# The second wave's expert choices are sorted into 13 tiles of 128 rows, and its rows go out to memory and back by indirect copies

## The chip, the cores and the metric

One core of one Trainium2 chip runs the whole program in one launch. The metric is the device time of that launch in microseconds (us). Five engines run their own instruction lists and meet at semaphores: TensorE (PE, matrix products), VectorE (DVE), ScalarE (ACT), GpSimd (POOL) and SyncE (SP), which issues the copies between memory and the on-chip buffer. All arithmetic is float32.

## The reference, cut to what matters

`x` is 8 batches of 128 tokens of 128 features. Two layers run one after the other. Each is a gated cross attention onto 77 context keys per batch (16 heads of 8) and then a gated feed-forward part. Layer 0's feed-forward part is a mixture of eight experts, two of which are chosen for each token; it is what the change touches:

```python
gate_logits = flat @ router_w                        # flat: 1024 x 128, router_w: 128 x 8
gate_probs = jax.nn.softmax(gate_logits, axis=-1)
topk_w, topk_idx = jax.lax.top_k(gate_probs, 2)
topk_w = topk_w / jnp.clip(topk_w.sum(-1, keepdims=True), EPS)
cw = jnp.zeros((T, E)).at[jnp.arange(T)[:, None], topk_idx].add(topk_w)
h = jax.nn.silu(jnp.einsum('td,edf->etf', flat, w1)) # w1: 8 x 128 x 256
y = jnp.einsum('etf,efd->etd', h, w2)                # w2: 8 x 256 x 128
out = jnp.einsum('etd,te->td', y, cw)
# the layers
x = x + tanh(g_xattn[0]) * L0_xattn(layernorm(x), ctx)
x = x + tanh(g_ffn[0])   * L0_moe(layernorm(x))
x = x + tanh(g_xattn[1]) * L1_xattn(layernorm(x), ctx, ctx)
x = x + tanh(g_ffn[1])   * L1_ffn(layernorm(x))      # weights mixed per batch from a gate over all its tokens
```

The reference computes all eight experts for every token and gives six of them the weight 0.

## The kernel before

**Waves.** The 8 batches stand as two waves of 4 batches (512 tokens). Layer 0's attention is one loop of 16 steps (batch, half of the heads). Then come the experts, then layer 1's attention (again 16 steps), then layer 1's feed-forward part with its mixed weights.

**Experts.** There are 16 expert steps, 8 for each wave. In one, TensorE makes the hidden layer `h` (`hidden`, two products with 512 columns), ScalarE applies Silu (`hidden` on ScalarE), TensorE makes `y` (`expert_out`, eight products with 128 columns), and VectorE adds it into `x`, scaled by the token's weight (`add_expert`, four instructions). The work of the second wave that must come before its experts (output product of attention, norm, router, choice of two experts) stands between the first wave's expert steps: on TensorE `turn_post0(1)` at n = 2, `post0(1)` at 3, `turn_experts(1)` at 5, `route(1)` at 6.

**Order.** Every engine's list is written out by hand, in program order, and nothing reorders it. PSUM banks are rings: `t` and `o` have two banks each, `a` and `s` one double bank each. A product waits until the bank that it takes has been read.

**Layer 1's start.** Between the last expert steps TensorE already makes the first wave's queries for layer 1 (`turn_queries(1, 0)`, `queries(1, 0)`) and the score products from which the row maxima come (`scores_for_max`), four ahead of the loop. The second wave's queries follow in loop steps 1 and 2, all 512 tokens at once.

**A step of layer 1's loop.** TensorE: `scores(i)` into ring `s`, `scores_for_max(i+4)` into ring `a`, a transpose of maxima or of outputs, `values(i-1)`. ScalarE: the exponential of the scores; it frees the one bank of ring `s` for the next step. VectorE: `maxima`, `shift_queries`, `outputs`.

**GpSimd** computes the reciprocal square roots of the norms (`inverse_root`: two instructions, the second a power), the routing weights' power (`routed`), and `add_bias`. **SyncE** loads everything at the start, later issues the twelve copies that spread layer 1's values (`vm<-vm`), and stores the output.

The helper names in the profile: line 272 is any product, line 265 any transpose, line 478 `expert_out`, line 374 `values`, line 896 Silu, line 1268 `add_expert`, line 1122 `maxima`.

## Time and profile before

| | us |
|---|---|
| median of 3 runs (lowest, highest) | 233.78 (233.71, 234.22) |
| the profiled execution | 233.75 |
| its span, first to last instruction | 231.9 |
| TensorE busy | 216.2 (93%) |
| VectorE busy | 134.4 (58%) |
| ScalarE busy | 108.5 (47%) |
| GpSimd busy | 30.8 (13%) |
| TensorE's granted clock | 0.998 of full |

TensorE is busy in nearly all slices of the span. The chain of waits followed back from the last instruction is on TensorE for 79% and on VectorE for 12%. The expert steps run from about 77 us to 142 us, layer 1's attention loop from 142.69 us to 188.7 us. A stretch's idle time of the other engines costs nothing as long as TensorE doesn't wait for them.

### The profile page before, as it was taken

What the parts mean: (1) busy time and instruction counts of PE and PEld (TensorE: products, weight loads), DVE (VectorE), ACT (ScalarE), POOL (GpSimd) and SP (SyncE); (2) the same over time, 40 slices, a digit from 0 to 9 for tenths busy, and PEclk for the clock granted to TensorE, in tenths of its full rate; (3) what the DMA queues carried; (4) which work ended last, traced back from release to release, by engine and by line L of the source; (5) the groups of instructions that cost most, each with busy time, mean ns of one, the idle gap of its engine ahead of it and who ended that gap; (6) DMA issues with size and microseconds to landing.
All of it is one profiled execution on the core that took longest, in us unless ns stands there. A gap on an engine that the chain in (4) does not pass through costs nothing.

```text
span 231.9 us, 4790 instructions
## 1 busy us (share of the span) xinstructions
PE 216.2 (93%) x1818; PEld 161.3 (70%) x1818; DVE 134.4 (58%) x441; ACT 108.5 (47%) x234; POOL 30.8 (13%) x57
## 2 busy tenths in 40 slices
PE   0799999999997999999999998999999998999894
PEld 0674666766676576868685676656667776999894
DVE  4888865666969666573852438724555255455311
ACT  4787395453552553427185243344344645003362
POOL 0702000042203312020140000400010112040000
PEclk9999999999999999999999999999999999999999
DMA  6999400000000341000000000000000000020011
GB/s 187 335 408 427 175 3 0 0 3 0 3 0 4 24 27 7 0 0 3 1 0 3 0 0 0 4 0 3 0 3 1 3 0 0 4 90 3 11 34 48
DMA packets 15165, 10.51 MB, mean 45 GB/s; under 512 B 10799, under 2 KB 13983, under 8 KB 14632
## 3 DMA queue, kind: packets, MB, share of 16 engines
q1 hardware_dynamic: 15143, 10.22, 14.1%
q8 instruction: 15, 0.25, 0.4%
q14 instruction: 7, 0.05, 0.1%
HBM read 9.37 MB, written 0.53 MB: 43 GB/s over the span
## 4 chain that ended last, share of the span: by engine, by line
PE 79%; DVE 12%; ACT 2%; DMA 2%; issue 2%; POOL 1%; SPq 0%; ACTq 0%; DVEq 0%
PE ps_s L272 19%; PE ps_a L272 16%; PE ps_o L478 11%; PE ps_o L374 10%; PE ps_t L272 8%; PE ps_t L265 7%; PE ps_o L272 4%; PE ps_t L649 3%; DMA x<-in_x 2%; DVE st L1043 1%; DVE mx L1122 1%; DVE x L1268 1%; DVE lin L1108 1%; ACT lin L865 1%; PE ps_s L278 1%
## 5 line engine op out<-in xcount | busy, mean ns | idle before, releaser
L877 ACT ACTIVATE p<-ps_s 103x768 f32<-103x768 f32 x32 | 25.9, 811 | 33.4 <-PE ps_s L272 33.4
L1122 DVE TENSOR_REDUCE mx<-ps_a 128x8 f32<-128x616 f32 x31 | 24.7, 798 | 20.2 <-PE ps_a L272 19.9
L478 PEld LDWEIGHTS ps_o<-moe,p 128*128 128x128 f32 x256 | 30.6, 192 | 5.3 <-issue 5.1
L478 PE MATMUL ps_o<-moe,p 128*128 128x128 f32 x256 | 31.3, 276 | 0.3 <-DVE x L1268 0.3
L1268 DVE SCALAR_TENSOR_TENSOR x<-ps_o,cw,x 128x128 f32<-128x128 f32 x64 | 18.0, 344 | 19.0 <-PE ps_o L478 18.9
L374 PE MATMUL ps_o<-p,vm 103*36 103x128 f32 x384 | 27.1, 277 | 0.0
L374 PEld LDWEIGHTS ps_o<-p,vm 103*36 103x36 f32 x384 | 18.9, 112 | 7.1 <-issue 6.7
L1022 ACT ACTIVATE q<-ps_o,mb 128x128 f32<-128x128 f32 x32 | 9.1, 368 | 21.5 <-PE ps_o L272 14.9
L896 ACT ACTIVATE p<-ps_s 128x1024 f32<-128x1024 f32 x8 | 8.2, 1025 | 18.7 <-PE ps_s L272 18.7
L724 POOL TENSOR_SCALAR nin<-mv 128x4 f32<-128x4 f32 (+2 forms) x14 | 3.1, 223 | 103.1 <-DVE mv L1046 96.3
L725 POOL TENSOR_TENSOR rstd<-nin,neghalf 128x4 f32<-128x4 f32 (+3 forms) x17 | 15.5, 913 | 1.4
L272 PE MATMUL ps_s<-linT,moe 128*128 128x512 f32 x32 | 15.3, 599 | 0.0
L272 PE MATMUL ps_a<-linT,moe 128*128 128x512 f32 x32 | 15.1, 595 | 0.0
L896 ACT ACTIVATE p<-ps_a 128x1024 f32<-128x1024 f32 x8 | 8.2, 1025 | 14.1 <-PE ps_a L272 14.1
L272 PE MATMUL ps_s<-q,mw 64*103 64x128 f32 x192 | 14.5, 283 | 0.0
L272 PE MATMUL ps_s<-q,kblk 64*103 64x128 f32 x192 | 14.4, 282 | 0.0
L272 PEld LDWEIGHTS ps_s<-q,kblk 64*103 64x103 f32 x192 | 11.2, 165 | 3.3 <-issue 2.7
L272 PEld LDWEIGHTS ps_s<-q,mw 64*103 64x103 f32 x192 | 11.1, 165 | 2.3 <-issue 1.8
L272 PE MATMUL ps_a<-kblk,q 64*128 64x308 f32 x64 | 11.6, 439 | 0.8 <-DVE mx L1122 0.8
L272 PE MATMUL ps_a<-mw,q 64*128 64x308 f32 x60 | 11.2, 450 | 0.8 <-DVE mx L1122 0.8
L885 ACT ACTIVATE oT<-ps_o 128x256 f32<-128x256 f32 x16 | 6.2, 384 | 10.6 <-PE ps_o L374 10.6
L792 ACT ACTIVATE linT<-ps_t 128x512 f32<-128x512 f32 (+1 forms) x12 | 6.1, 506 | 7.6 <-PE ps_t L265 7.6
(180 smaller groups left out, 355.7 us busy)
## 6 DMA issues: line engine op xcount, KB each, us to landing
tw<-in_tw SPq DMA_DIRECT2D x2, 2048.0 KB, 14.7
moe<-in_moe SPq DMA_DIRECT2D x2, 1024.0 KB, 9.0
x<-in_x SPq DMA_DIRECT2D x1, 512.0 KB, 5.3
base<-in_base SPq DMA_DIRECT2D x2, 256.0 KB, 8.1
attn<-mb_row SPq DMA_DIRECT2D x1, 512.0 KB, 3.7
out<-x SPq DMA_DIRECT2D x8, 64.0 KB, 1.5
w<-in_w SPq DMA_DIRECT2D x1, 384.0 KB, 5.8
mw<-in_ctx SPq DMA_DIRECT2D x1, 308.0 KB
```

The costliest lines, as they stand in the source:

```text
L265: ins = pe.transpose(dst, src, ident[0:n, 0:n])
L272: ins = pe.matmul(out, lhsT, rhs, start=True, stop=True)
L374: ins = pe.matmul(o[64 * r:64 * r + VW, a * TOK:(a + 1) * TOK], vm[layer][:, b, c, a, r, :], p32[0:CH, n % PRING, r, c * TOK:(c + 1) * TOK ...
L478: ins = pe.matmul(p[:, k * D:(k + 1) * D], hT[:, n % 2, c, k * TOK:(k + 1) * TOK], moe2[:, n % E0, c, :], start=(c == 0), stop=(c == CK0 - 1))
L649: ins = pe.matmul(p[:, 0:D], uT[:, b % 2, c, :], mw[:, 1, b, c * D:(c + 1) * D], start=(c == 0), stop=(c == CK1 - 1))
L725: pool.tensor_tensor(rstd[0:p, i, 0:n], nin[0:p, i, 0:n], neghalf[0:p, 0:n], ALU.pow).then_inc(sem("rstd"), 1)
L877: act.activation(p32[0:CH, n % PRING, :, :], bank(key)[0:CH, :, 0:NC * TOK], ACT.Exp).then_inc(bank_free(key), 1)
L885: act.activation(oT[:, b % 2, :], bank(key)[:, 0:HALVES * TOK], ACT.Identity).then_inc(bank_free(key), 1)
L896: act.activation(hT[:, n % 2, :, :], bank(("h", n))[:, :, :], ACT.Silu).then_inc(bank_free(("h", n)), 1)
L1022: ins = act.activation(uT[:, b % 2, c, :], bank(("u", b))[:, c * TOK:(c + 1) * TOK], ACT.Gelu_apprx_tanh, bias=mb1[:, c, b:b + 1])
L1122: dve.tensor_reduce(mx[:, b % 3, a, :].rearrange("t (r c) -> t r c", r=SIDES)[:, :, 32:32 + HG], bank(key)[:, :, 0:KEYS].rearrange("t r (h ...
L1268: ins = dve.scalar_tensor_tensor(out=x[:, b, :], in0=bank(("y", n))[:, k * D:(k + 1) * D], scalar=cw[:, w, k, e:e + 1], in1=x[:, b, :], op ...
```

## The change

The first wave's eight expert steps stay. For the second wave only experts 0 and 1 are still computed for all 512 tokens (`DENSE = 2`, `EXPERTS = 10`). For experts 2 to 7 each (token, choice) pair gets a row number, so that the rows of one expert stand together and every expert's rows begin at a multiple of 128; 13 tiles of 128 rows hold them in all cases. A choice of expert 0 or 1 gets a row behind the tiles that holds zero. The steps:

1. TensorE counts: `count_slots`, five small products with a triangular matrix and with ones over the marks `seen` of the chosen experts. VectorE turns the counts into row numbers (`place_slots`: `slot_u`) and into each tile's expert (`tile_u`), 15 instructions.
2. GpSimd writes the second wave's normed rows to `slots_in` in memory, by 8 indirect copies of 128 rows (4 batches, 2 choices).
3. SyncE reads each tile's expert into a register (`value_load`) and loads that expert's weights (256 KB) into one of twelve buffers; after 8 of these it waits for the scattered rows and loads the tiles' rows in three copies (2, 5 and 6 tiles), then 4 more weights, the 13th once the first buffer is free.
4. Per tile TensorE makes a transpose, 2 products, 2 products; ScalarE moves the transpose and applies Silu; VectorE copies the result; SyncE stores it to `slots_out`.
5. GpSimd gathers the results by 8 indirect copies in two halves (batches 4 and 5, then 6 and 7). VectorE adds them in loop steps 3 and 6 (`add_back`) and norms them one step later; TensorE makes these two halves' queries in steps 5 and 9.

Also: the second wave's output product, norm and router move to expert steps 1 to 3; the maxima of layer 1 are made three steps ahead instead of four, with their transpose ahead of them, as in layer 0; ScalarE waits in loop step 2 for all tile stores, whose source shares its buffer; layer 1's attention results are added once the bias of their own wave is in (before, of both); `moe1` and `moe2` are loaded from one array with rows of 1 KB.

```diff
+DENSE = 2
+EXPERTS = E0 + DENSE
+TILES = 2 * WB * TOK // 128 + E0 - DENSE - 1
+TBUF, TGROUPS = 12, [0, 4, 8, 12, TILES]
+TROWS = [0, 2, 7, TILES]
-AHEAD_A = [3, 4]
-TURN_M = [1, 2]
+AHEAD_A = 3
+TURN_M = 1
-MASKS_AT = [3, 5, 8, 9]
+MASKS_AT = [3, 4, 5, 6]
+Q1_BACK, Q1_MAKE = [3, 6], [5, 9]
...
# TensorE
+            def tile_turn(j):
+                if j in TROWS:
+                    pe.wait_ge(sem(f"tile_rows{TROWS.index(j)}"), 16)
+                turn(("txT", j), "t", lambda p: [(p[:, 0:128], tile_x[:, j, :], 128)])
+            def tile_hidden(j):
+                wait_read(pe, ("txT", j))
+                if j in TGROUPS:
+                    g = TGROUPS.index(j)
+                    pe.wait_ge(sem(f"tile_weights{g}"), 16 * (TGROUPS[g + 1] - j))
+                product(("th", j), "sa"[j % 2], lambda p: ... for c in range(CK0)])
+            def tile_out(j):
+                wait_read(pe, ("th", j))
...
             for n in range(EXPERTS):
-                expert_out(n)
...
+                expert_out(n, beside_expert)      # n == 1: turn_post0(1), 3: route(1), 4: count_slots()
+                if n == 1:
+                    post0(1)
                 if n + AHEAD < EXPERTS:
                     hidden(n + AHEAD)
                 if n == 2:
-                    turn_post0(1)
...
                     turn_experts(1)
+            turn_queries(1, 0)
+            idle_products(3)
+            queries(1, 0)
+            scores_for_max(1, 0)
+            scores_for_max(1, 1, "s")
+            tile_turn(0)
+            tile_turn(1)
+            scores_for_max(1, 2)
+            turn_maxima(1, 0)
+            for j in range(TILES + 1):
+                if 0 < j and j + 1 < TILES:
+                    tile_turn(j + 1)
+                if j < TILES:
+                    tile_hidden(j)
+                if j:
+                    tile_out(j - 1)
...
# GpSimd
-                if n == E0 - 1:
-                    inverse_root(("q1", 0))
...
+            pool.wait_ge(sem("slot_rows"), 1)
+            pool.wait_ge(sem("slots_cleared"), 16)
+            for pick in range(2):
+                for k in range(WB):
+                    pool.indirect_dma_start(
+                        slots_in, bass.IndirectOffsetOnAxis(slot_u[:, pick * WB + k:pick * WB + k + 1], 0),
+                        lin[:, 1, k, :], None).then_inc(sem("scattered"), 16)
+            inverse_root(("q1", 0))
+            add_bias(0)
+            pool.wait_ge(sem("tiles_stored"), 16 * TILES)
+            for half in range(2):
+                for k in range(2 * half, 2 * half + 2):
+                    for pick in range(2):
+                        if half and k % 2 and pick:
+                            inverse_root(("q1h", 0))
+                        pool.indirect_dma_start(mid[:, pick, k, :], None, slots_out, ...)
+            inverse_root(("q1h", 1))
...
# SyncE
+            for j in range(TGROUPS[2]):
+                tile_weights(j)
+            sp.wait_ge(sem("scattered"), 16 * 2 * WB)
+            for g in range(3):
+                ...
+                sp.dma_start(tile_x[:, j:j1, :], slots_in[128 * j:128 * j1, :].rearrange("(j p) d -> p j d", p=128)
+            for j in range(TGROUPS[2], TBUF):
+                tile_weights(j)
```

On TensorE, at the end of the expert steps and up to layer 1's loop, where `moe` is the experts' weights, `mw` the tile weights' buffers, `y4` the tiles' rows and `kblk1` layer 1's keys, there stands before:

```order
L478 MATMUL ps_o0<-moe,p32 128x128 x8
L272 MATMUL ps_a<-linT,moe 128x512 x2
L478 MATMUL ps_o1<-moe,p32 128x128 x8
L272 MATMUL ps_a<-kblk1,q2 128x308 x2
L272 MATMUL ps_s<-linT,moe 128x512 x2
L478 MATMUL ps_o0<-moe,p32 128x128 x8
L272 MATMUL ps_a<-kblk1,q2 128x308 x2
L265 MATMUL ps_t0<-const,mx 128x128 x2
L478 MATMUL ps_o1<-moe,p32 128x128 x8
L272 MATMUL ps_a<-kblk1,q2 128x308 x2
L272 MATMUL ps_s<-q2,kblk1 103x128 x6
```

Now, from the last dense step to the second tile:

```order
L534 MATMUL ps_o1<-moe,p32 128x128 x8
L303 MATMUL ps_t0<-const,lin 128x128 x4
L316 MATMUL ps_s<-ones 128x128 x3
L310 MATMUL ps_t1<-linT,w1 128x512
L310 MATMUL ps_t0<-linT,w1 128x512
L310 MATMUL ps_a<-kblk1,q2 128x308 x2
L310 MATMUL ps_s<-kblk1,q2 128x308 x2
L303 MATMUL ps_t1<-const,y4 128x128
L303 MATMUL ps_t0<-const,y4 128x128
L310 MATMUL ps_a<-kblk1,q2 128x308 x2
L303 MATMUL ps_t1<-const,mx 128x128 x2
L310 MATMUL ps_s<-linT,mw 128x128 x2
```

The queries and score products have moved from between the expert steps to behind the last of them, and the tiles' small products stand where steps with 512 tokens stood.

On GpSimd, from the second wave's routing power to layer 1's feed-forward part, there stands before:

```order
L730 TENSOR_TENSOR ediff<-euler,gap 128x4
L724 TENSOR_SCALAR nin<-mv 128x4
L725 TENSOR_TENSOR rstd<-nin,neghalf 128x4
L737 TENSOR_TENSOR x<-x,tgbo 128x512
L724 TENSOR_SCALAR nin<-mv 128x4
L725 TENSOR_TENSOR rstd<-nin,neghalf 128x4
L737 TENSOR_TENSOR x<-x,tgbo 128x512
```

Now the indirect copies stand among them:

```order
L860 TENSOR_TENSOR ediff<-euler,gap 128x4
L904 DMA slots_in<-lin,slot_u 2688x128 x8
L854 TENSOR_SCALAR nin<-mv 128x4
L855 TENSOR_TENSOR rstd<-nin,neghalf 128x4
L867 TENSOR_TENSOR x<-x,tgbo 128x512
L918 DMA mid<-slots_out,slot_u 128x128 x7
L854 TENSOR_SCALAR nin<-mv 128x2
L855 TENSOR_TENSOR rstd<-nin,neghalf 128x2
L918 DMA mid<-slots_out,slot_u 128x128
L854 TENSOR_SCALAR nin<-mv 128x2
L855 TENSOR_TENSOR rstd<-nin,neghalf 128x2
```

The root of the first wave's query norm now stands behind eight copies, and the root of the first gathered half behind seven.

## Rows read from the trace of the kernel before

**Rows 1.** Windows: length, busy us (instructions) of each engine, clock, DMA share, GB/s.
```profile
110.60:142.69 32.09, 32.09 (x185) 22.49 (x184) 16.71 (x63) 13.94 (x20) 3.49 (x4) 1.00 0.00 1
142.69:188.68 45.99, 45.15 (x497) 30.86 (x493) 23.23 (x65) 21.12 (x39) 4.27 (x7) 1.00 0.01 2
```

**Rows 2.** Chain of waits, expert steps: start us, length us, what.
```profile
110.75 1.72 PE ps_s L272 x4
112.47 1.78 PE ps_o L478 x16
...
119.48 0.44 PE ps_t L265 x4
```

**Rows 3.** Timeline of TensorE: start us, us, engine, line, operation, what ended a wait.
```profile
92.49 2.02 PE L478 MATMUL ps_o<-moe,p 128*128 128x128 f32 x16 [0.30 <-DVE x L1268]
...
107.91 0.95 PE L272 MATMUL ps_t<-router,linT 128*128 128x8 f32 x8
...
142.69 0.82 PE L272 MATMUL ps_s<-q,kblk 64*103 64x128 f32 x12
144.28 0.79 PE L272 MATMUL ps_a<-kblk,q 64*128 64x308 f32 x4 [0.77 <-DVE mx L1122]
...
148.50 0.91 PE L272 MATMUL ps_s<-q,kblk 64*103 64x128 f32 x12
```

**Rows 4.** Chain of waits, layer 1's loop: queries, then one step.
```profile
151.08 1.91 PE ps_t L272 x4
152.99 0.84 PE ps_s L272 x12
153.83 0.52 PE ps_a L272 x4
154.35 0.37 PE ps_t L265 x2
154.72 0.78 PE ps_o L374 x12
```

**Rows 5.** Timeline of ScalarE at the end of the expert steps.
```profile
138.61 1.28 ACT L994 ACT_TABLE_LOAD   x1
143.62 0.81 ACT L877 ACTIVATE p<-ps_s 103x768 f32<-103x768 f32 x1 [3.50 <-PE ps_s L272]
```

**Rows 6.** Groups by form: count, busy us, mean ns of one, idle us before.
```profile
L896 ACT ACTIVATE p<-ps_a 128x1024 f32<-128x1024 f32 x8 | 8.2, 1025 | 14.1 <-PE ps_a L272 14.1
L792 ACT ACTIVATE linT<-ps_t 128x512 f32<-128x512 f32 x7 | 4.2, 593 | 2.7 <-PE ps_t L265 2.7
L792 ACT ACTIVATE linT<-ps_t 128x256 f32<-128x256 f32 x5 | 1.9, 384 | 5.0 <-PE ps_t L265 5.0
L725 POOL TENSOR_TENSOR rstd<-nin,neghalf 128x2 f32<-128x2 f32 x5 | 3.5, 699 | 0.4
```

**Rows 7.** Timeline of VectorE: second wave's choice of experts, its first and last instruction; norm.
```profile
109.19 0.19 DVE L1239 TENSOR_REDUCE mm<-logit 128x4 f32<-128x32 f32 x1
...
111.65 0.16 DVE L1247 TENSOR_TENSOR gap<-mm 128x4 f32<-128x4 f32 x1
111.73 1.12 DVE L1268 SCALAR_TENSOR_TENSOR x<-ps_o,cw,x 128x128 f32<-128x128 f32 x4
...
114.45 0.86 DVE L1043 BATCH_NORM_STATS2 st<-x 128x6 f32<-128x128 f32 x4
115.35 0.38 DVE L1046 BATCH_NORM_AGGREGATE mv<-st 128x2 f32<-128x6 f32 x4
...
117.21 1.12 DVE L1108 TENSOR_SCALAR lin<-x,mv,rstd 128x128 f32<-128x128 f32 x4 [0.32 <-POOL rstd L725]
```

**Rows 8.** SyncE's copies by line: ns min/median/max of the issue; times to landing.
```profile
L683 SPq DMA_DIRECT2D vm<-vm x12: 776/858/1802, 73.8 to 85.4; - x12
```

**Rows 9.** SyncE's output stores, the same view.
```profile
L693 SPq DMA_DIRECT2D out<-x x8: 332/332/338, 218.3 to 229.6; - x8
...
DMA to landing us min/median/max: 1.5/1.5/2.8
```

More of the change, by code:

```diff
@@ L8 @@
 F32 = mybir.dt.float32
+U32 = mybir.dt.uint32
 ACT = mybir.ActivationFunctionType
@@ L326, in queries, with turn_queries_half, queries_half @@
                                         linT[:, w * WT:(w + 1) * WT])])
+            def turn_queries_half(half):
+                pe.wait_ge(sem("lin_q1"), 2 + half)
+                turn(("q1hT", half), "t",
+                     lambda p: [(p[:, k * TOK:(k + 1) * TOK], lin[:, 1, 2 * half + k, :], 128) for k in range(2)])
+            def queries_half(half):
+                wait_read(pe, ("q1hT", half))
+                for a in range(HALVES):
+                    product(("q1h", half, a), "t",
+                            lambda p: [(p[:, 0:2 * TOK], w1[:, W_Q + 128 * a:W_Q + 128 * (a + 1)],
+                                        linT[:, WT + 2 * TOK * half:WT + 2 * TOK * (half + 1)])])
             def wait_keys(layer, a, b):
@@ L336, in scores_for_max @@
                 b, a = n // HALVES, n % HALVES
-                wait_read(pe, (f"q{layer}", b // WB, a))
+                if layer and b >= WB:
+                    wait_read(pe, ("q1h", (b - WB) // 2, a))
+                else:
+                    wait_read(pe, (f"q{layer}", b // WB, a))
                 wait_keys(layer, a, b)
@@ L409, in attention @@
                         values(layer, i - LAG)
+                    if late:
+                        queries_half(Q1_MAKE.index(i))
+                        scores_for_max(layer, i + AHEAD_A)
                     beside(i)
@@ L872, in attention @@
                     if i < STEPS:
+                        if layer and i == 2:
+                            act.wait_ge(sem("tiles_stored"), 16 * TILES)
                         if n >= PRING:
@@ L975, in _ @@
             act.activation(spare[:, :], tg[:, 0:2], ACT.Silu)
-            for n in range(AHEAD):
-                hidden(n)
+            squares_post(1)
+            hidden(0)
+            hidden(1)
             for n in range(EXPERTS):
@@ L988, in _, with tile_turned @@
                         mask_keys1(MASKS_AT.index(n), h)
-                if n == E0 + 1:
-                    turned("q1T", 0)
-                if n == E0 + 2:
-                    queries(1, 0)
+            turned("q1T", 0)
+            queries(1, 0)
+            def tile_turned(j):
+                key = ("txT", j)
+                if j >= WB:
+                    wait_full(act, ("th", j - WB))
+                move(key, linT[:, WT + 128 * (j % WB):WT + 128 * (j % WB + 1)], bank(key)[:, 0:128])
+            tile_turned(0)
+            tile_turned(1)
+            for j in range(TILES):
+                if 0 < j and j + 1 < TILES:
+                    tile_turned(j + 1)
+                if j >= 2:
+                    wait_full(act, ("ty", j - 2))
+                key = ("th", j)
+                wait_full(act, key)
+                act.activation(hT[:, j % 2, :, 0:128], bank(key)[:, :, 0:128], ACT.Silu).then_inc(bank_free(key), 1)
             act.wait_ge(sem("loaded_gatec"), 16)
@@ L996, in beside_layer1 @@
             def beside_layer1(i):
-                if i == 1:
-                    turned("q1T", 1)
-                if i == 2:
-                    queries(1, 1)
+                if i in Q1_MAKE:
+                    half = Q1_MAKE.index(i)
+                    key = ("q1hT", half)
+                    move(key, linT[:, WT + 2 * TOK * half:WT + 2 * TOK * (half + 1)], bank(key)[:, 0:2 * TOK])
+                    for a in range(HALVES):
+                        key = ("q1h", half, a)
+                        move(key, q2[:, a, WT + 2 * TOK * half:WT + 2 * TOK * (half + 1)], bank(key)[:, 0:2 * TOK],
+                             scale=HD ** -0.5, bias=bias_q[:, a:a + 1])
                 for m, step in enumerate(ENDS[:LATE + 1]):
@@ L1164, in attention @@
                         outputs(layer, (i - TURN_O) // 2)
+                    if late:
+                        maxima(layer, i + AHEAD_A)
                     beside(i)
@@ new lines, in tile_done, with add_back @@
+            def tile_done(j):
+                key = ("ty", j)
+                wait_full(dve, key)
+                dve.tensor_copy(tile_y[j], bank(key)[:, 0:D]).then_inc(bank_free(key), 1)
+            def add_back(half):
+                dve.wait_ge(sem(f"gathered{half}"), 16 * 4)
+                for pick in range(2):
+                    for k in range(2 * half, 2 * half + 2):
+                        ins = dve.scalar_tensor_tensor(out=x[:, WB + k, :], in0=mid[:, pick, k, :],
+                                                       scalar=mm[:, 5 + pick, k:k + 1], in1=x[:, WB + k, :],
+                                                       op0=ALU.mult, op1=ALU.add)
+                    link(ins)
+                statistics(("q1h", half), lambda k: x[:, WB + 2 * half + k, :], 2)
@@ L1274, in queries_start, with queries_norm_half @@
+            def queries_norm_half(half):
+                normalise(("q1h", half), lambda k: lin[:, 1, 2 * half + k, :],
+                          lambda k: x[:, WB + 2 * half + k, :], 2).then_inc(sem("lin_q1"), 1)
             def queries_start(w):
@@ L1531 @@
         "router": v["L0_ffn_router_w"],
[L1532 to L1533 removed]
+        "moe": cat([v["L0_ffn_w1"], v["L0_ffn_w2"].reshape(E0, CK0, 128, D).transpose(0, 2, 1, 3).reshape(
+            E0, 128, CK0 * D)], 2),
+        "sorter": sorter,
         "gate1": v["L1_ffn_gate_w1"].T,
```

260 lines of the change are left out of this document (172 added, 88 removed).

## The prediction

> **What bounds the kernel now.** I read the windows first. In the stretch of the second wave's experts TensorE is busy for all of its 32.09 us, VectorE for 16.71, ScalarE for 13.94 and GpSimd for 3.49; in layer 1's loop TensorE is busy for 45.15 of 45.99 us [rows 1]. The clock is 1.00 in both, so a duration read in one place holds in the other. Then the chain of waits: in these stretches it runs on TensorE, one expert step being 1.72 us of hidden products and 1.78 us of output products, 3.50 us together [rows 2]. So products that are dropped there are time, for as long as nothing that is added comes late. The only large wait at the seam is 0.77 us before the score product at 144.28, for a maximum [rows 3].
>
> **Up to the second wave's experts.** Before, the eighth output product ends at 110.75 [rows 2]. The moved parts (transposes, output product, router) are the same instructions. VectorE now does the second wave's scaling ahead of its first addition, and by my walk through its list the transposes at n = 1 and n = 2 find their data 0.4 us early. The 0.30 us wait of an output product for an addition [rows 3] goes. New are: the router product, half an output step (0.89) after the transposes (0.44), against a Silu of 1.02 and a move of 0.59 on ScalarE in front of it, 0.3 to 0.45 us of wait, I take 0.45 [rows 2, 6]; `count_slots`, 10 instructions where the router's 8 took 0.79 to 0.95, about 0.9 us [rows 3]; and behind `place_slots` and `route_weights(1)` on VectorE, 22 small instructions at 0.224 us (12 took from 109.19 to 111.65, eleven starts), the fifth addition comes at 105.2 and ends at 106.3, where the seventh output product wants its bank at 106.15: 0.15 us [rows 7]. Sum: 0.45 + 0.9 + 0.15 - 0.3 = 1.2 us, so the eighth output product ends at 111.95.
>
> **Dense rest, queries, tiles.** Behind it stand one hidden (1.72) and two outputs (3.57): 117.25. Transposes 0.44; the move of 0.59 is partly filled by the idle products: 118.3. Queries 1.72: 120.0. Two score products at 0.79, two transposes 0.37, a third score product 0.72, the maxima's transposes 0.37: about 123.0 [rows 2 to 4]. A tile is two plus two products of 128 columns; eight such took 1.78 us [rows 2], 0.223 each. 13 x 4 x 0.223 = 11.6, eleven transposes at 0.11 = 1.2, and 0.3 us of the last Silu uncovered: 13.1 us. ScalarE needs per tile a move and a Silu, below 2 x 0.384 = 0.77 us [rows 6], against 1.0 us on TensorE, so TensorE sets the pace. Layer 1's first scores start at 136.1 instead of 142.69 [rows 3].
>
> **Into the loop.** The table load of 1.28 us [rows 5] was hidden by the last dense step; now it follows the last Silu (135.7) and the first exponential starts at 137.2. It holds the only bank of ring `s`, so step 1's scores wait until 138.0 (0.6 us lost; the 0.77 us wait of before goes). Step 1 is 0.84 + 0.37 + 0.52 + 0.78 = 2.5 us [rows 4]: step 2 starts at 140.5, before at 148.50 [rows 3], 8.0 us earlier.
>
> **Rest of the loop.** Before, 148.50 to 188.68 [rows 1, 3], 40.2 us. It loses the whole wave's queries (1.91 [rows 4]) and gains one more score product (0.52), two half waves of queries (each transposes 0.37, products half of 1.91 plus 0.1: 2.85 in all) and about 0.2 us of wait for ScalarE's moves at each. 40.2 - 1.9 + 0.5 + 2.85 + 0.4 = 42.05: the loop ends at 182.5, which is 6.2 us earlier. Everything behind it is unchanged.
>
> **What has to be hidden.** Let s be the time that GpSimd needs for one indirect copy. No row shows one. The nearest rows are SyncE's copies: 0.33 us for an output store [rows 9] and 0.78 to 1.80 us for the `vm` copies of many small pieces, whose twelve issues stand 1.05 us apart (73.8 to 85.4) [rows 8]. So s lies between 0.33 and 1.80; I take 1.05, since an indirect copy also goes piece by piece. Landing: 1.5 to 2.8 us from issue [rows 9], I take 2.0.
> - Out: `slot_rows` comes 11 small instructions after the counts, at 102.8. The queries' root now stands behind 8 copies. Root and its links 1.5 us (115.73 to 117.21), norm 1.12 [rows 7]: ready at 105.4 + 8s; wanted at 117.25. Slack until s = 1.48.
> - Rows: 102.8 + 8s + 2.0, plus 2.4 for issue and landing of the first two tiles' load, wanted at 121.6. Slack until s = 1.8. SyncE does 8 register loads with 8 weight loads in front, w each, from 103.7 on: slack until w = 1.9. For w there is only the copy part, 0.33 to 1.80 [rows 8, 9]; I take 1.2.
> - Back: the last tile's store has landed at 136.1 + 0.3 + 0.4 + 1.5 = 138.3. ScalarE's wait in step 2 is for 141.3: hidden. The first half's additions need 138.3 + 4s + 2.0 by 145.4 (step 3): s = 1.27. Its root stands behind 7 copies: 138.3 + 7s + 1.0 (root of two columns, 0.70 [rows 6], and links) + 0.7 (norm), wanted by step 5's transposes at 148.9: s = 1.27 again.
>
> Loads of twelve weights (3 MB) and the clearing of 1.4 MB stand where DMA share is 0.00 [rows 1] or behind all start loads; the smaller pieces of `moe` land long before 77 us. I cost these at nothing; the cover is some 40 us.
>
> **Sum.** Profiled run 233.75 (0.03 below the median of 233.78) - 6.2 = 227.55, about 227.6 us. With s beyond its points the time grows by 7 x (s - 1.27) + 8 x (s - 1.48).
>
> **Rivals.**
> 1. Copies at 1.3 to 1.8 us, as the dearest `vm` copy (1.80) [rows 8]. For: indices per row. Against: they carry one long run per row, the `vm` ones many short ones. At s = 1.55 it is 2.0 + 0.6 = 2.6 us: 230.2. Chance 0.18.
> 2. The slower side: GpSimd's copies take twice what I assume, s = 2.1, because VectorE keeps them from being made. VectorE is busy for half of this stretch [rows 1] and in it runs 11 weight and tile instructions, statistics and norms from buffer to buffer [rows 7]. Then 7 x 0.83 + 8 x 0.62 = 10.8 us are lost against 6.2 won: 4.6 us slower than before, 238.4. It decides from s = 1.80 on (15s = 6.2 + 8.9 + 11.8). Against: GpSimd's powers among VectorE's work show one length, 0.70 us for five [rows 6]. Chance 0.16.
>  The Trainium skill, SBUF — State Buffer, "SBUF: two separate sides", has a rule that speaks for this: a copy issued from GpSimd gets its descriptors from GpSimd, which is locked out while VectorE runs a two-port operation; it gives 0.62 us alone and 3.1 us beside one. No row here shows such a copy.
> 3. Register loads hold SyncE: w = 2.4 puts the first rows' load at 103.7 + 19.2 + 2.4 = 125.3 instead of 121.6. 3.7 us lost: 231.3. For: each load must come back before the next copy is issued. Against: nothing but my taking 1.2. Chance 0.08.
> 4. The tile loop doesn't run at TensorE's pace but at a round of waits, 1.45 us per tile instead of 1.0: 5.9 us lost, 233.5. Against: each product waits for something made one whole tile earlier. Chance 0.06.
>
> **Chances and range.** Forecast 0.52, its own range 226.3 to 229.0. Faster by over 0.2% (0.47 us, about what a measurement of this kernel tells from no change): 0.52 + 0.17 + 0.07 + 0.02 = 0.78. Slower: rival 2 and a little of 4, 0.18. Same: 0.04. The range takes in rivals 1, 3 and 4 and half of a gain beyond my walk: 225.6 to 235.4.
>
> **What would show it.** TensorE's first layer 1 scores at 136 (a wait in front of the queries' transposes for a norm: the copies out; in front of the first tile's transpose for a load: SyncE). A tile every 1.0 us. Step 1's scores waiting 0.6 us for the exponential. In step 5 no wait for the norm of `lin`; if there is one, its releaser is the root behind seven copies, and the spacing of the copies on GpSimd's queue gives s directly. A loop of the same length as before plus 1 us. Wrong would be: a spacing over 1.3 us, or fewer than 6 us between the starts of the two loops.

## The result and the profile after

The changed kernel takes 232.5 us (median of 6 runs, 232.17 to 232.75) against 234.22 of the kernel before beside it: a ratio of 0.993, 95% interval 0.991 to 0.994. So it is faster, by 1.7 us and not by the 6.2 us of the forecast, and 232.5 lies 4.9 us above the forecast. A second measurement gives 0.991 (0.990 to 0.993). The profiled run took 232.75 us with a span of 230.9; the 1.85 us around the span are those of before, so the spans can be compared: 231.9 and 230.9.

The windows of the changed kernel, cut at the router's first product, the end of the eighth output product, the first tile, layer 1's first scores, step 2, and the last pair's first transpose. Columns as in [rows 1]:

```profile
0.00:78.00 78.00, 66.92 (x633) 47.94 (x633) 56.32 (x193) 43.07 (x100) 13.96 (x34) 1.00 0.41 134
78.00:113.12 35.12, 34.79 (x207) 25.92 (x207) 25.24 (x115) 18.96 (x36) 12.09 (x14) 1.00 0.27 56
113.12:124.72 11.60, 11.52 (x69) 7.50 (x67) 7.39 (x27) 4.71 (x9) 3.57 (x5) 1.00 0.79 243
124.72:138.35 13.63, 13.47 (x117) 12.96 (x115) 4.47 (x14) 8.50 (x25) 0.00 (x0) 1.00 0.26 78
138.35:143.03 4.68, 4.14 (x48) 2.76 (x47) 2.18 (x4) 2.44 (x4) 1.61 (x2) 1.00 0.14 40
143.03:187.88 44.85, 42.89 (x458) 29.49 (x456) 23.88 (x68) 19.99 (x40) 11.15 (x16) 1.00 0.04 12
187.88:230.90 43.02, 38.64 (x316) 35.75 (x314) 18.17 (x39) 13.75 (x46) 4.88 (x8) 1.00 0.08 26
```

The kernel before, at the same marks where it has them:

```profile
0.00:76.68 76.68, 66.79 (x633) 47.59 (x633) 56.01 (x190) 43.11 (x100) 13.95 (x33) 1.00 0.33 117
...
142.69:148.50 5.81, 4.97 (x53) 3.17 (x49) 5.45 (x19) 1.62 (x2) 1.77 (x3) 1.00 0.01 1
148.50:188.56 40.06, 40.06 (x445) 27.57 (x444) 17.66 (x47) 19.49 (x37) 2.50 (x5) 1.00 0.01 2
188.56:231.90 43.34, 38.63 (x316) 35.75 (x314) 18.14 (x39) 13.75 (x46) 4.88 (x8) 0.99 0.09 25
```

Layer 1's first scores stand at 138.35 instead of 142.69, 4.34 us earlier, and step 2 is 5.47 us earlier. Then the loop gives 4.79 us back: 44.85 instead of 40.06 us. TensorE, which had no idle time there, is now idle for 1.96 us (44.85 less 42.89) and has 2.83 us more of work. VectorE has 23.88 us of work there instead of 17.66.

GpSimd's timeline, the scatters and then the gathers (start us, us, what, and what ended its wait):

```profile
104.39 1.23 POOL L904 DMA_INDIRECT slots_in<-lin,slot_u  x1 [3.19 <-DVE slot_u L1464]
...
113.52 0.96 POOL L904 DMA_INDIRECT slots_in<-lin,slot_u  x1 [0.30 <-issue]
115.93 0.19 POOL L854 TENSOR_SCALAR nin<-mv 128x4 f32<-128x4 f32 x1 [1.45 <-DVE mv L1212]
...
141.12 1.07 POOL L918 DMA_INDIRECT mid<-slots_out,slot_u  x1 [21.29 <-DMA slots_out<-y]
142.49 0.97 POOL L918 DMA_INDIRECT mid<-slots_out,slot_u  x1 [0.30 <-issue]
...
148.76 0.94 POOL L918 DMA_INDIRECT mid<-slots_out,slot_u  x1 [0.31 <-issue]
150.69 0.19 POOL L854 TENSOR_SCALAR nin<-mv 128x2 f32<-128x2 f32 x1 [0.98 <-DVE mv L1212]
...
151.88 1.11 POOL L918 DMA_INDIRECT mid<-slots_out,slot_u  x1 [0.19 <-issue]
```

One copy holds GpSimd for about 0.96 us and the next starts 0.30 us behind it, so the time s of one copy is 1.26 us. Behind the scatters GpSimd waits 1.45 us for VectorE's statistics, behind seven gathers 0.98 us. Neither group makes anything late: the gather that the first additions need last is issued at 145.01 and lands about 2.5 us later, at 147.5, and VectorE comes to them at 148.53. Now TensorE and VectorE in steps 3 to 6, the first half wave's place:

```profile
145.16 0.90 PE L310 MATMUL ps_s<-q,kblk 64*103 64x128 f32 x12
146.00 0.44 PE L303 MATMUL ps_t<-const,mx 128*128 128x128 f32 x2
146.37 0.79 PE L310 MATMUL ps_a<-kblk,q 64*128 64x308 f32 x4
...
150.38 0.91 PE L310 MATMUL ps_s<-q,kblk 64*103 64x128 f32 x12
151.53 0.41 PE L303 MATMUL ps_t<-const,mx 128*128 128x128 f32 x2 [0.25 <-DVE mx L1288]
152.38 0.44 PE L303 MATMUL ps_t<-const,lin 128*128 128x128 f32 x2 [0.44 <-DVE lin L1274]
...
153.93 1.13 PE L310 MATMUL ps_t<-linT,w 128*128 128x256 f32 x4
155.19 0.30 PEld L310 LDWEIGHTS ps_a<-kblk,q 64*128 64x128 f32 x4 [0.53 <-ACT q L938]
155.19 0.79 PE L310 MATMUL ps_a<-kblk,q 64*128 64x308 f32 x4
155.81 0.82 PE L310 MATMUL ps_s<-q,kblk 64*103 64x128 f32 x12
157.04 0.79 PE L310 MATMUL ps_a<-kblk,q 64*128 64x308 f32 x4 [0.41 <-DVE mx L1288]
```

```profile
148.20 0.29 DVE L1306 TENSOR_TENSOR attn<-ps_t,rden 128x128 f32<-128x128 f32 x1
148.53 1.26 DVE L1482 SCALAR_TENSOR_TENSOR x<-mid,mm,x 128x128 f32<-128x128 f32 x4
149.83 0.49 DVE L1209 BATCH_NORM_STATS2 st<-x 128x6 f32<-128x128 f32 x2
150.35 0.25 DVE L1212 BATCH_NORM_AGGREGATE mv<-st 128x2 f32<-128x6 f32 x2
150.63 0.80 DVE L1288 TENSOR_REDUCE mx<-ps_a 128x8 f32<-128x616 f32 x1
151.72 0.60 DVE L1274 TENSOR_SCALAR lin<-x,mv,rstd 128x128 f32<-128x128 f32 x2 [0.29 <-POOL rstd L855]
...
156.09 0.80 DVE L1288 TENSOR_REDUCE mx<-ps_a 128x8 f32<-128x616 f32 x1 [2.26 <-PE ps_a L310]
```

VectorE starts the additions directly behind `attn`, with no wait for a gather. But 2.0 us of additions and statistics stand ahead of a maximum that TensorE wants at 151.3. The norm comes later still: it waits 0.29 us more for GpSimd's root, which can't start before the same statistics. These are the waits of 0.25 and 0.44 us. The wait of 0.41 us at 157.04 is of another kind: VectorE was idle for 2.26 us before the maximum at 156.09. Here the score product of step 5 stands behind the queries, so that of step 6 follows it by only 1.85 us and takes the same bank, which the maximum has not read yet. The second half wave brings 0.39 us at 166.64 (a third transpose in the ring `t`, which has two banks and waits for VectorE's shift of the queries to read the first) and 0.21 us at 171.23, again a score product behind a maximum.

### The profile page after: what moved, and what is told of

Its sections match the earlier page's. It is cut to its first block, busy times and chain, and to the rows that moved or that the text cites. A ratio compares the mean times of both kernels' runs of the same rounds, so it can differ in the third digit from the quotient of the medians.

```text
span 230.9 us, 5020 instructions
## 1 busy us (share of the span) xinstructions
PE 212.4 (92%) x1835; PEld 162.3 (70%) x1835; DVE 137.6 (60%) x457; ACT 111.4 (48%) x257; POOL 47.3 (20%) x76
## 3 DMA queue, kind: packets, MB, share of 16 engines
q0 software_dynamic: 512, 1.05, 1.4%
## 4 chain that ended last, share of the span: by engine, by line
PE 81%; DVE 9%; ACT 3%; DMA 3%; issue 2%; SPq 1%; POOL 0%; ACTq 0%; DVEq 0%
PE ps_s L310 19%; PE ps_a L310 17%; PE ps_o L427 10%; PE ps_t L303 8%; PE ps_t L310 8%; PE ps_o L534 7%; PE ps_o L310 4%; PE ps_t L747 3%; DMA const<-in_const 3%; PE ps_o L571 2%; DVE mx L1288 2%; PE ps_s L316 2%; DVE st L1209 1%; DVE lin L1274 1%; ACT q L938 1%
## 5 line engine op out<-in xcount | busy, mean ns | idle before, releaser
L1288 DVE TENSOR_REDUCE mx<-ps_a 128x8 f32<-128x616 f32 x30 | 23.9, 797 | 17.8 <-PE ps_a L310 17.5
L534 PEld LDWEIGHTS ps_o<-moe,p 128*128 128x128 f32 x160 | 19.4, 192 | 3.8 <-issue 3.3
L534 PE MATMUL ps_o<-moe,p 128*128 128x128 f32 x160 | 20.0, 276 | 0.0
L854 POOL TENSOR_SCALAR nin<-mv 128x2 f32<-128x2 f32 (+2 forms) x15 | 3.2, 214 | 66.6 <-DVE mv L1212 59.9
L938 ACT ACTIVATE linT<-ps_t 128x128 f32<-128x128 f32 (+2 forms) x26 | 9.8, 379 | 12.5 <-PE ps_t L303 12.5
L1435 DVE SCALAR_TENSOR_TENSOR x<-ps_o,cw,x 128x128 f32<-128x128 f32 x40 | 11.2, 343 | 3.8 <-PE ps_o L534 3.6
L918 POOL DMA_INDIRECT mid<-slots_out,slot_u x8 | 7.9, 984 | 23.3 <-DMA slots_out<-y 21.3
L1297 DVE TENSOR_TENSOR q<-ps_t,q 128x256 f32<-128x256 f32 x16 | 6.8, 424 | 9.4 <-PE ps_t L303 9.2
L310 PE MATMUL ps_a<-linT,moe 128*128 128x512 f32 x20 | 9.5, 597 | 0.0
L747 PE MATMUL ps_t<-mw,q 128*128 128x128 f32 x64 | 8.5, 278 | 1.0 <-DVE mw L1690 0.7
```

Of the source, the lines that this page charges most:

```text
L310: ins = pe.matmul(out, lhsT, rhs, start=True, stop=True)
L534: ins = pe.matmul(p[:, k * D:(k + 1) * D], hT[:, n % 2, c, k * TOK:(k + 1) * TOK], moe2[:, n % E0, c, :], start=(c == 0), stop=(c == CK0 - 1))
L747: ins = pe.matmul(p[:, 0:D], uT[:, b % 2, c, :], mw[:, 1, b, c * D:(c + 1) * D], start=(c == 0), stop=(c == CK1 - 1))
L918: pool.indirect_dma_start(mid[:, pick, k, :], None, slots_out, bass.IndirectOffsetOnAxis(slot_u[:, pick * WB + k:pick * WB + k + 1], 0)).t ...
L938: act.activation(dst, src, ACT.Identity, bias=bias, scale=scale).then_inc(bank_free(key), 1)
L1288: dve.tensor_reduce(mx[:, b % 3, a, :].rearrange("t (r c) -> t r c", r=SIDES)[:, :, 32:32 + HG], bank(key)[:, :, 0:KEYS].rearrange("t r (h ...
```

## The experiments

Ratios are to the kernel before on the same chip; the changed kernel itself is at 0.993 and 0.991. "The loop" is step 2 to the last pair's first transpose in the profile: 40.06 us before, 44.85 changed, 44.86 in its second profile.

**1. The changed kernel again.** No edit.

> The changed kernel once more, unchanged, so that it stands beside the versions of this chip. Both theories expect 232.2 to 232.7 us. Its first layer's first attention output (36.6 us in its first profile, 35.7 and 35.9 in the two experiments that leave its start alone) tells whether the late start of the first profile belongs to the kernel: Theory A (it does) expects 36.4 to 36.8, Rival B (it varies from run to run) 35.5 to 36.1.

Measured 232.04 us (0.9914, 0.990 to 0.993). First attention output at 36.0 us: Rival B. Over the six profiles with this start (the first, this one, and experiments 2, 3, 7 and 10 below) it is 35.6 to 36.6, so at most a part of the 1.3 us lateness of the first profile (36.6 against 35.3) belongs to the kernel.

**2. The order inside a step.**

```
                     if i < STEPS:
                         scores(layer, i)
+                    late = layer and i in Q1_MAKE
+                    if layer and i + AHEAD_A < STEPS and not late:
+                        scores_for_max(layer, i + AHEAD_A)
                     turn_maxima_of(layer, i)
...
-                    if turned:
+                    if turned and (layer == 0 or late):
                         shift_queries(layer, n // HALVES)
                     if i + AHEAD_A < STEPS and not late:
                         maxima(layer, i + AHEAD_A)
+                    if turned and layer and not late:
+                        shift_queries(layer, n // HALVES)
```

> The changed kernel, with the order of the kernel before inside a step of layer 1's loop: TensorE does the score product for the maxima and then turns the maxima, and VectorE takes the maxima and then shifts the queries (the two late steps keep their order). Theory A (the loop is 4.8 us longer mainly because of this order, 0.2 us a pair of steps and two to three waits of 0.25 to 0.44 us): step 2 to the end of the loop falls from 44.85 us to about 43.5, the time by 1 to 1.5 us. Rival B (with the shorter lead of the changed kernel the shift of the queries comes too late behind the maxima, and the next step's score product waits for it): no gain or a loss, 0 to 2 us, with a wait for VectorE in front of the even steps' score products.

Measured 231.13 us (0.988, 0.987 to 0.990), 0.7 to 1.0 us better than the changed kernel by its two ratios. Its loop:

```profile
142.10:186.32 44.22, 41.90 (x457) 29.36 (x457) 23.57 (x67) 19.99 (x40) 11.21 (x16) 1.00 0.05 13
```

TensorE's work falls by 0.99 us (42.89 to 41.90), its idle time rises from 1.96 to 2.32, for a wait for the shift of the queries appears as well, once (0.24 us for `q` at 160.79), though in front of another product than the score product that Rival B named. Theory A was right about the order's cost and not about the waits, of which none went (0.36, 0.44, 0.41, 0.39 and 0.21 us are left); the loop gained 0.63 us and not 1.3.

**3. No gathers.**

```
-            pool.wait_ge(sem("aside_cleared"), 16)
-            pool.wait_ge(sem("tiles_stored"), 16 * TILES)
...
-                        pool.indirect_dma_start(
-                            mid[:, pick, k, :], None, slots_out,
...
+            inverse_root(("q1h", 0))
             inverse_root(("q1h", 1))
...
-                dve.wait_ge(sem(f"gathered{half}"), 16 * 4)
```

> The changed kernel without the eight gathers: GpSimd goes straight to the reciprocal roots, and VectorE adds what lies in the buffer that the gathers would fill, without a wait. So the second wave lacks the results of experts 2 to 7 (the output is another one). Theory A (the gathers are hidden: VectorE reaches the addition 0.0 us before them and later): the time falls by at most 0.3 us. Rival B (the way back through memory sets the second wave's queries): the two half-wave query turns no longer wait (0.44 us at 152.38 and its like later), and the time falls by 1 us or more.

Measured 231.62 us (0.990, 0.988 to 0.991), 0.4 to 0.7 us better by ratio, between the theories. Its trace decides:

```profile
150.87 0.41 PE L303 MATMUL ps_t<-const,mx 128*128 128x128 f32 x2 [0.25 <-DVE mx L1277]
151.70 0.44 PE L303 MATMUL ps_t<-const,lin 128*128 128x128 f32 x2 [0.42 <-DVE lin L1263]
...
156.36 0.79 PE L310 MATMUL ps_a<-kblk,q 64*128 64x308 f32 x4 [0.41 <-DVE mx L1277]
```

These waits, and the 0.39 us of step 9, are the same to 0.02 us without a single gather, so they are not the gathers' doing. The loop is 44.50 us, 0.35 shorter, all of it in step 10, where the wait of 0.21 us is gone. It goes in experiment 7 too, with all gathers there, so it can't be put down to them. In both its maximum starts 0.35 us sooner behind its product, and no view shows what holds it in the changed kernel.

**4. The short rows at the start, in the kernel before.**

```
-            load("moe1", moe1[:, :, :], io["moe1"])
-            load("moe2", moe2[:, :, :, :], io["moe2"])
+            load("moe1", moe1[:, :, :], io["moe"].rearrange("e p f -> p e f")[:, :, 0:F0])
+            load("moe2", moe[:, 1, :, :], io["moe"].rearrange("e p f -> p e f")[:, :, F0:2 * F0])
```

> The kernel before, with its expert weights loaded at the start from one array in which an expert's two matrices lie behind each other (1 KB in a row, 2048 rows, instead of 3 and 4 KB), as in the changed kernel, and nothing else. Theory A (these short rows alone make the start late): the router's product moves from 76.68 us to about 77.4 to 78.0 and the time from 234.2 to 235.0 or more. Rival B (rows of 1 KB cost nothing; the start is late for the sorting table and the clearing writes): under 0.3 us.

Measured 234.02 us (1.000, 0.999 to 1.002). Rival B: 1 KB rows cost nothing in the end. The router's product is at 77.20 us in its profile; in experiment 8, whose start is that of the kernel before, it is at 77.15.

**5. Long rows and the sorting table last, in the changed kernel.** The same edit the other way round, and `load("sorter", ...)` behind `tw1`.

> The changed kernel, with the first wave's expert weights loaded at the start from two arrays of their own (3 and 4 KB in a row, as in the kernel before), and the sorting table loaded last instead of between the experts and the gates. Theory A (the start is late because of how these loads queue): the router's product, at 77.98 us in the changed kernel and 76.68 in the kernel before, comes back to about 76.7 to 77.2, and the whole time falls by as much, 0.8 to 1.3 us, to about 231.5. Rival B (the start is late for the two clearing writes and the extra instructions, not for the order or the rows of the loads): the router's product stays within 0.2 us of 77.98 and the time within 0.3 us of 232.5.

Measured 231.88 us (0.9915, 0.990 to 0.993), the ratio of the changed kernel or 0.3 us better. In its profile the router's product stands at 76.84 us, where Theory A wants it, but with the changed kernel's own start it is at 76.99 to 77.38 in five profiles beside the first one's 77.98. The gain of 0.8 to 1.3 us in time that Theory A expected isn't there.

**6. The clearing writes later.** Both moved from behind the start's loads to behind the spread of layer 1's values.

> The changed kernel with the two clearing writes of the memory tensors moved in SyncE's queue from the end of the loads at the start to behind the spread of layer 1's values, so that they don't share the DMA engines with the loads. Theory A (the start of the changed kernel is late because the clearing fills the engines up to 30 us): 0.4 to 0.8 us shorter, first attention output at 35.3 instead of 36.0 us. Rival B (the start's difference is one of runs): within 0.3 us of the changed kernel.

Measured 232.38 us (0.993, 0.992 to 0.994), first attention output at 36.2 us. Rival B. With 4 and 5, none of the three start edits is worth the 1.3 us.

**7. The adding back split over two steps.**

```
+                k, i = 2 * half + part, norm_no[("q1h", half)]
+                dve.wait_ge(sem(f"gathered{k}"), 16 * 2)
...
-                if i in Q1_BACK:
-                    add_back(Q1_BACK.index(i))
+                if i + 1 in Q1_BACK:
+                    add_back(Q1_BACK.index(i + 1), 0)
+                if i in Q1_BACK:
+                    add_back(Q1_BACK.index(i), 1)
```

> The changed kernel with the work of VectorE on the gathered rows split: the first batch of a half wave is added back one step earlier (at the end of steps 2 and 5), where VectorE has gaps of 1.2 to 1.3 us, the second batch with the statistics stays. Theory A (TensorE waits in steps 5 and 9 because 2.0 us of this work stand ahead of the maxima): the maxima come 0.8 us earlier, the waits of 0.25, 0.44 and 0.39 us go, and the time falls by 0.6 to 1.1 us. Rival B (the first two gathers land too late for step 2, or the waits are set by the chain of root, norm and turn whatever stands ahead): within 0.3 us.

Measured 230.87 us (0.988, 0.986 to 0.989), 0.9 us better by ratio than the changed kernel beside it (0.991), 1.2 by the medians. TensorE in step 5:

```profile
150.23 0.44 PE L303 MATMUL ps_t<-const,mx 128*128 128x128 f32 x2
150.68 0.44 PE L303 MATMUL ps_t<-const,lin 128*128 128x128 f32 x2
151.28 0.41 PE L303 MATMUL ps_t<-const,oT 128*128 128x128 f32 x2 [0.16 <-DVE q L1297]
```

The 0.25 and 0.44 us are gone, for 0.16 behind them; the 0.21 of step 10 went too, the 0.39 of step 9 stayed. The loop: 43.97 us. Theory A, but for step 9; the 0.41 us of step 6, which it hadn't named, stayed as well.

**8. The changed kernel's order, in the kernel before.**

```
-AHEAD_A = [3, 4]
-TURN_M = [1, 2]
+AHEAD_A = [3, 3]
+TURN_M = [1, 1]
...
-                    if layer == 0:
-                        turn_maxima_of(layer, i)
+                    turn_maxima_of(layer, i)
...
-                    if layer:
-                        turn_maxima_of(layer, i)
```

> The kernel before, with layer 1's loop in the order and with the lead of the changed kernel: three steps ahead instead of four, maxima turned one step ahead instead of two, and turned before the score product; nothing else. Theory A (this order alone costs 0.2 us in each pair of steps and lets VectorE's work come late): 1 to 2 us longer, 235 to 236. Rival B (the order is worth nothing, the changed kernel's loop is long for the half-wave queries alone): within 0.3 us of 233.9.

Measured 234.93 us (1.004, 1.003 to 1.006), 0.9 to 1.0 us slower. Its loop, without any half wave, scatter or gather:

```profile
148.44:189.88 41.44, 41.44 (x449) 28.14 (x448) 18.95 (x48) 19.46 (x37) 2.31 (x5) 1.00 0.01 2
```

1.38 us longer, all of it TensorE's work: one more score product in the window (0.72 us here, which stood in front of it before) and 0.66 us from the order of the same instructions. Rows of before to set beside the changed kernel's at 145.16 to 146.37:

```profile
155.43 0.91 PE L272 MATMUL ps_s<-q,kblk 64*103 64x128 f32 x12
156.17 0.69 PE L272 MATMUL ps_a<-kblk,q 64*128 64x308 f32 x4
156.78 0.44 PE L265 MATMUL ps_t<-const,mx 128*128 128x128 f32 x2
157.15 0.85 PE L374 MATMUL ps_o<-p,vm 103*36 103x128 f32 x12
```

From the scores to the values it is 1.72 us with the score product first (155.43 to 157.15), and 1.93 us with the transposes first (145.16 to 147.09, where what follows starts): 0.2 us in each odd step.

**9. Three edits together** (2, 5 and 7).

> The changed kernel with three edits together: the expert weights loaded at the start from arrays of their own and the sorting table last, the score product before the turn of the maxima in layer 1, and the adding back split over two steps. Theory A (the three gains of 0.3 to 0.6, 0.6 to 1.3 and 0.6 to 1.1 us are in different places and add up): 229.7 to 231.0. Rival B (they overlap: the waits in steps 5 and 9 take back what the order gives): 231.0 to 231.6, no better than the order alone.

Measured 230.15 us (0.984, 0.982 to 0.986): Theory A's range. The gains of 2 and 7 add up; the loads of 5 gave none that can be told. Loop 43.02 us.

**10. Four more scatters.**

```
+            for k in range(WB):
+                pool.indirect_dma_start(
+                    slots_more, bass.IndirectOffsetOnAxis(slot_u[:, k:k + 1], 0),
+                    lin[:, 1, k, :], None).then_inc(sem("more"), 16)
             inverse_root(("q1", 0))
```

> The changed kernel with four more scatters (the first choices' rows once more, into a memory tensor that nothing reads) on GpSimd behind the eight and ahead of the first wave's roots for its queries. Theory A (the scatters cost 1.26 us each and have 1.45 us of cover, the time that GpSimd then waits for VectorE): 4 x 1.26 - 1.45 = 3.6 us longer, 235.6 to 236.2. Rival B (GpSimd's copies are beside the path until far more of them; the tiles and not the queries set what follows): under 1 us. Rival C (a copy beside VectorE's work takes longer than the eight show): over 4.5 us.

Measured 237.72 us (1.015, 1.013 to 1.017), 5.3 to 5.5 us more than the changed kernel by its two ratios. The profiled run is the one of 236.81 us; counted from the first attention output, it is 5.1 us longer than both profiles of the changed kernel. TensorE at the queries, and the clock (the column after the engines) in two windows:

```profile
116.79 0.83 PE L535 MATMUL ps_o<-moe,p 128*128 128x128 f32 x6
121.25 0.68 PE L304 MATMUL ps_t<-const,lin 128*128 128x128 f32 x4 [3.62 <-DVE lin L1279]
121.74 1.47 PE L317 MATMUL ps_s<-ones 128*128 128x128 f32 x6
123.00 2.96 PE L311 MATMUL ps_t<-linT,w 128*128 128x512 f32 x4
```

```profile
117.00:121.00 4.00, 0.62 (x6) 0.43 (x4) 0.93 (x4) 0.00 (x0) 2.51 (x4) 1.00 0.88 276
121.00:125.00 4.00, 3.75 (x13) 2.73 (x14) 2.35 (x9) 0.64 (x2) 1.28 (x1) 0.59 0.73 233
```

The wait is 3.62 us, just the 4 x 1.26 - 1.45 of Theory A: twelve copies, one length, 0.96 us. What came on top is not Rival C's: behind the wait the granted clock is 0.59, most of the 4 us at the lower of its levels (1.2 GHz), and the queries take 2.96 us instead of 1.98, the idle products 1.47 instead of 0.83. From the transposes to the first score product it is 4.64 us instead of 3.26, 1.4 us more; with the wait of 3.62 us that is 5.0 of the 5.1. So the cover of 1.45 us is real, and the time beyond it cost more than the copies themselves. Where the median's further 0.9 us over the profiled run comes from stays open.

**11. Another ring for the score product behind the queries.**

```
+                        scores_for_max(layer, i + AHEAD_A, "s" if i - 1 in Q1_MAKE else "a")
...
+                    if i == Q1_MAKE[0] and layer:
+                        turn_queries_half(0)
                     if LAG <= i < STEPS + LAG:
                         values(layer, i - LAG)
```

> The kernel of the three edits together (230.15 us), with two more: in the steps behind the half-wave queries (6 and 10) the score product for the maxima is written to the other ring of banks, so that it doesn't wait for VectorE to read the bank before it, and in step 5 the normalised rows are turned behind the attention output instead of ahead of it. Theory A (the waits of 0.41 and 0.22 us are on the path): 229.3 to 229.9. Rival B (the wait moves to the next scores, whose bank the product then takes): 230.0 to 230.5.

Measured 232.02 us (0.992, 0.990 to 0.993), 1.8 to 1.9 us worse than the three edits alone, beyond both theories:

```profile
155.87 0.79 PE L310 MATMUL ps_s<-kblk,q 64*128 64x308 f32 x4 [1.06 <-ACT p L1029]
```

Ring `s` has one bank, which the scores have just filled; the product waits 1.06 us for their exponential, here and at 170.64, where it had waited 0.41 and nothing for the maximum. The loop is 45.07 us, 2.05 more, 0.65 and 1.21 of it in steps 6 and 10. The moved turn brings nothing either: it now waits 0.40 us for the bank of the turned maxima.

**12. Another ring for the turned half wave**, on top of 9.

```
-                turn(("q1hT", half), "t",
+                turn(("q1hT", half), "o",
```

> The kernel of the three edits together (230.15 us), with the second wave's normalised rows turned into the ring of banks that the attention values use, not into the ring that the turned maxima and the turned attention outputs share. Theory A (the wait of 0.39 us in step 9 ends with VectorE's shift of the queries only because the third turn of the step needs the bank of the first): that wait goes and the time falls by 0.3 to 0.5 us, to 229.7 to 229.9. Rival B (the values' ring is just as full, or the half-wave query product behind it becomes the one that waits): 230.0 to 230.5.

Measured 229.28 us (0.980, 0.979 to 0.982), the fastest version: 0.9 us better than 9 by ratio, 2.6 to 2.9 better than the changed kernel and 4.6 better than before. The wait of step 9 is gone:

```profile
162.61 0.91 PE L310 MATMUL ps_s<-q,kblk 64*103 64x128 f32 x12
...
163.72 0.38 PE L303 MATMUL ps_o<-const,lin 128*128 128x128 f32 x2
```

```profile
142.18:184.45 42.27, 41.35 (x456) 29.43 (x456) 24.06 (x67) 19.96 (x40) 11.20 (x16) 1.00 0.05 14
```

Theory A, with twice its gain: beside the 0.39 us of waits 0.36 us of TensorE's work went (41.71 to 41.35), in steps 5 and 9, which are 0.17 and 0.59 us shorter in all. What of a transpose into another ring makes that work shorter wasn't tried.

## Why the prediction was right in sign and wrong in size

The span should have been 6.2 us shorter and is 1.0. The forecast's own sign of being wrong came too: 4.34 us between the starts of the two loops, where it asked for 6. On the same marks, forecast against measured:

| stretch | forecast | measured | late |
|---|---|---|---|
| start, to the router's product | 76.68 | 77.98 | 1.30 |
| to the eighth output product | 35.27 | 35.14 | -0.13 |
| to the first tile | 11.05 | 11.60 | 0.55 |
| 13 tiles | 13.1 | 13.63 | 0.53 |
| first scores to step 2 | 4.4 | 4.68 | 0.28 |
| loop from step 2 | 41.91 | 44.85 | 2.94 |
| behind it | 43.34 | 43.02 | -0.32 |

The sum is 5.15 us. (The forecast's loop is 40.06 + 1.85, its terms on these marks.)

**What bounds the kernel now; up to the second wave's experts.** Right. TensorE's time there was time, and the 1.2 us of additions came out as 1.1: the router's wait was 0.33 us for 0.45, `count_slots` 1.04 for 0.9, and the 0.15 us for the fifth addition didn't come.

**Dense rest, queries, tiles.** The mechanism was right: a tile every 1.0 us at TensorE's pace (rival 4's round of waits of 1.45 us didn't come). 0.55 us was lost ahead of the tiles: from the queries' transposes to their product it is 1.35 us where I had 1.05, and the product takes 1.91 for 1.72. The tiles lost 0.53 us, a seam between products of other shapes and the wait for the last Silu: the last eight instructions take 1.33 us, 0.44 more than at 0.223 for each two, where I took 0.3.

**Into the loop.** Right: step 1's scores wait 0.54 us for the exponential behind the table load, forecast 0.6.

**What has to be hidden.** Right, and with some luck: s is 1.26 us where I took 1.05, with slack until 1.27 and 1.48, and no row had told them apart. On the trace there is more room than this 0.01 us, since VectorE comes to the additions 1.0 us behind the last gather they need. Further, w is 1.21 (eight weight loads from 106.0 to 114.5; taken 1.2), landing of a gather 2.5 (taken 2.0, counted from the end of the copy's s). No wait of TensorE ends with a copy. Rivals 1 and 3 fall with these sizes. So does rival 2: in 104.39 to 114.48 VectorE is busy for 6.17 of 10.09 us and the copies take 0.96 us there, 0.94 beside the loop. The one copy beside a norm from buffer to buffer (151.88, norm at 151.72) takes 1.11 us; the first gather, also behind a pause, takes 1.07. The Trainium skill's rule that the forecast weighed (SBUF — State Buffer, "SBUF: two separate sides") speaks of VectorE's two-port operations; no row says which of these instructions are such, so the trace doesn't test the rule, and no copy here takes its 3.1 us. Experiment 10 shows that the way out would have been next, and that a long wait costs clock besides, which the formula 8 x (s - 1.48) doesn't have.

**Rest of the loop.** This step failed; it is 2.94 of the 5.15 us. "40.2 - 1.9 + 0.5 + 2.85 + 0.4" counted TensorE's instructions and two waits for ScalarE's moves. Two of its parts were too small.
- *Idle time: 1.96 us for the 0.4.* The two waits for ScalarE's moves came, 0.13 us each (the score product at 155.19 stands ready for `q` behind the queries' product, which ends at 155.06). The other 1.70 us are waits for VectorE, for which the sum had nothing. Of these 0.25 and 0.44 come from VectorE's queue. I had followed the half wave's rows through GpSimd and asked when they arrive, and not what VectorE's 2.0 us of adding and statistics push back: the maximum behind them, and GpSimd's root, which I let start behind the seventh copy and which waits for the statistics. On the forecast's own marks the additions start at 145.4; with 2.0 us of adding and statistics, 1.0 of root and 0.7 of norm the rows are ready at 149.1, wanted at 148.9, so late at any s. Experiment 3 shows that it isn't the gathers, 7 that it is this work. The 0.41 and 0.39 us are waits for banks and not for this work: both stay in 7, another ring takes the 0.39 away in 12, and for the 0.41 no run has a cure (11 made it 1.06). The 0.21 us stay open.
- *Work: 2.83 us for 1.45.* The order (score product behind the transposes) is worth 0.99 by experiment 2 and 0.66 by 8. The premise that "a duration read in one place holds in the other" failed, and not by the clock, which is 1.00 in both: a score product takes 0.52 us in the chain [rows 4] and 0.72 behind transposes. A part of the rest is in the half-wave queries, whose product of 256 columns is busy for 1.13 us in each half and not 1.05; some 0.2 us aren't placed.

In experiment 12, with the order, the adding back and the ring mended, the loop takes 42.27 us for the forecast's 41.91. TensorE's work there, 41.35 us, is a little under what the forecast had (40.06 + 1.45); its idle time is 0.92 us for 0.4, with waits of 0.22 and 0.41 us for VectorE still in it. So the work was rightly sized for a better order than the changed kernel has.

**"Everything behind it unchanged", and the start.** Behind the loop right (0.32 shorter). The start was costed at nothing and the first profile has 1.30 us there. Experiments 5 and 6 take away each new load and win nothing that can be told, and 4 adds the short rows to the kernel before and loses nothing; the first attention output is 0.3 to 0.7 us behind before's 35.3 in the other profiles with this start, while the two variants of the kernel before are themselves at 35.7 and 35.8. Most of it is spread between runs, which also explains why the medians differ by 1.7 us and the profiles by 1.0. Two places early in the program hold 1.0 of the 1.30 us: TensorE's first wait for the constants' load ends 0.39 us later (8.04 and 7.65 us), and the product `ps_s<-y1T,w` (12.54 and 12.15) takes 2.03 us for 1.43. That product takes 1.20 us in the changed kernel's second profile and 2.18 in experiment 6, and anything between over the others; why isn't shown. What part of the lateness is the kernel's stays open, under half a microsecond.

The result came on the side that had 0.78, and 232.5 lies inside the range of 225.6 to 235.4, though outside the forecast's own 226.3 to 229.0. That the wide range held it is luck: its upper part stood for rivals 1, 3 and 4, and none of the four came. Each asked whether something new would be late, none whether something old would be pushed back by it.

## What to carry to other kernels

When work moves off the bounding engine into a loop that this engine fills to the last 1%, walk through the queue of every engine that gets the new work (here VectorE, 17.66 to 23.88 us of 45) and ask which of its old results, behind the new ones, somebody wants at a fixed moment, and through which other engine the new results have to go. Put such work in pieces into the gaps, and in front of a buffer ring's next user count who holds its banks: a third transpose in a ring of two waited for the first. A duration belongs to an order: a product read behind one neighbour can be 0.2 us longer behind another.

## What the hardware showed that I had not expected

- An indirect copy of 128 rows of 512 bytes holds GpSimd for 0.94 to 0.98 us (1.07 to 1.23 the first of a group), and the next starts 0.30 us later, in all 16 copies of this kernel (0.19 behind GpSimd's root), with VectorE busy for 6.17 of the 10.09 us of the scatters. A gather lands 2.5 us from its issue (median of eight).
- A register load, its check and the copy that uses it take SyncE 1.21 us together (0.27 of it the load).
- 3.62 us without work of TensorE brought the granted clock from 1.00 to 0.59 over the following 4 us, and cost 1.4 us there; gaps of 0.2 to 0.5 us in the loop left it at 1.00.
- The same four score products take 0.69 us behind scores and 0.79 behind transposes, and the scores in front of them 0.74 and 0.84 to the next start.
